# Macaron block with a state-space middle layer: y summed token-major, the tail by batches, the last expert weights held back, and one B-scaled token tile of each state moved to VectorE

### Which function is being tuned?

```python
x = x + 0.5 * ffn(layernorm(x))      # top-1 of 8 experts; FFN = 512
x = x + attn(layernorm(x))           # d_inner 256, d_state 16, 4-tap convolution, dt_rank 64
x = x + 0.5 * ffn(layernorm(x))      # the same weights again

def ffn(x):
    route = softmax(x @ router_w + router_b)
    # for the token's best expert e, times its probability:
    #   a, g = split(x @ w1[e]);  silu(a) * g @ w2[e]

def attn(x):
    xc, z = split(x @ W_in)
    xc = silu(conv(xc))
    dt_r, B, C = split(xc @ W_x)
    dt = softplus(dt_r @ W_dt + b_dt)
    # for each of 2 batches, 16 states s and 256 channels, over 1024 tokens t:
    #   h[t] = exp(dt[t] * A[s]) * h[t-1] + dt[t] * xc[t] * B[t, s]
    #   y[t] += h[t] * C[t, s]
    y = (y + xc * D_skip) * silu(z)
    return layernorm(y @ W_out) * ln_g + ln_b
```

### What does the change do?

The sum over states is built token-major: each product with C is added to PSUM by eight transposing passes with the product as the stationary matrix, and y, silu(z) and the gate follow that layout. The skip term enters as small products spread over the loop. Of the eight B-scaled tiles of a state, ScalarE makes seven and VectorE one. Since y is token-major, it is transposed back before the output product, in four chunks; the output's layer norm runs once for each batch. GpSimd adds ln_b after its last product of the loop and scales two token tiles of the tail in place of four. In the first expert layer the last three experts' weights are loaded only when the first five have landed and the third gather is there, and each copy of w1 waits for its own half of the weights. Cut to its core:

```diff
-    SPLIT = 5
+    EARLY_EXPERTS = 5
...
         TB = L // P
...
         xc = sb("xc", [P, NH, N])
-        silu_z = sb("silu_z", [P, NH, N])
+        silu_z = sb("silu_z", [P, NT, NH * P])
...
-        loaded_w = sem("loaded_w")
+        loaded_w = [sem("loaded_w_early"), sem("loaded_w_rest")]
+        experts_landed = sem("experts_landed")
...
+                if arrives:
+                    dve.wait_ge(experts_landed, e + 1)
...
             dve.wait_ge(f["tile_expert_ready"], 1)
-            dve.wait_ge(w1_signal, w1_count)
+            if not arrives:
+                dve.wait_ge(M["w1_again"], 16 * E)
...
-            keep_warm(12, 0)
-            pe.wait_ge(loaded_w, 16 * 2 * E)
+            keep_warm(24, 0)
...
                 for e in range(E):
-                    if e == SPLIT:
+                    if e == EARLY_EXPERTS:
                         store_rows(sp, FF[0])
-                    sp.dma_start(w1_sb[:, e * 2 * F:(e + 1) * 2 * F], w1[e]).then_inc(loaded_w, 16)
+                        sp.wait_ge(loaded_w[0], 32 * EARLY_EXPERTS)
+                        sp.sem_inc(experts_landed, EARLY_EXPERTS)
+                        sp.wait_ge(xs_loaded[2], 16)
+                    half = loaded_w[e >= EARLY_EXPERTS]
+                    sp.dma_start(w1_sb[:, e * 2 * F:(e + 1) * 2 * F], w1[e]).then_inc(half, 16)
                     sp.dma_start(w2_sb[:, e * FC * D:(e + 1) * FC * D].rearrange("p (c d) -> p c d", c=FC),
-                                 w2[e].rearrange("(c p) d -> p c d", p=P)).then_inc(loaded_w, 16)
+                                 w2[e].rearrange("(c p) d -> p c d", p=P)).then_inc(half, 16)
+                sp.wait_ge(loaded_w[1], 32 * (E - EARLY_EXPERTS))
+                sp.sem_inc(experts_landed, E - EARLY_EXPERTS)
...
-        y_bank = [two_banks(Y_AT + 2 * h) for h in range(NH)]
-        POOL_GROUP = NG - 1
+        y_bank = [two_banks(Y_AT + 2 * q) for q in range(CPB)]
+        yzT = xc
+        yzT_bank = [dBx_bank[0], dBx_bank[0], y_bank[0], y_bank[1]]
+        o_bank = [psum[:, (c + 2) % NC, :] for c in range(NC)]
+        SKIP_BEHIND = range(8, 8 + 2 * TB, 2)
...
                     pool.wait_ge(M["summed"], k - HC_RING + 1)
                 nc.gpsimd.tensor_tensor(hC[:, k % HC_RING, :], H[:, k % H_RING, :], C_sb[:, j % C_RING, :],
                                         ALU.mult).then_inc(M["hC_ready"], 1)
-                if k in PLUS_B:
-                    half = PLUS_B.index(k)
-                    rows = x_tok[:, half * NT // 2:(half + 1) * NT // 2, 0:D]
-                    pool.wait_ge(M["norm"]["xn_even"], len(XN_VECTOR))
...
-                    nc.gpsimd.tensor_tensor(rows, rows, ln_b_sb[:].unsqueeze(1).broadcast_to([P, NT // 2, D]),
-                                            ALU.add).then_inc(M["x_plus_b"], 1)
-            pool.wait_ge(M["out_norm"]["xn_even"], GROUP // 2 * (POOL_GROUP + 1))
-            pool.wait_ge(M["out_norm"]["xn_odd"], GROUP // 2 * (POOL_GROUP + 1))
-            pool_chain(pool, scale_rows(nc.gpsimd, POOL_GROUP))
-            pool_chain(pool, add_rows(nc.gpsimd, POOL_GROUP))
+            for b in range(B):
+                rows = x_tok[:, batch_tiles[b], 0:D]
+                nc.gpsimd.tensor_tensor(rows, rows, ln_b_sb[:].unsqueeze(1).broadcast_to([P, TB, D]),
+                                        ALU.add).then_inc(M["x_plus_b"], 1)
+            pool.wait_ge(M["x_plus_b"], B)
+            pool.wait_ge(M["out_norm"]["xn_even"], NT // 2)
+            pool.wait_ge(M["out_norm"]["xn_odd"], NT // 2)
+            pool_chain(pool, scale_rows(nc.gpsimd, POOL_TILES))
+            pool_chain(pool, add_rows(nc.gpsimd, POOL_TILES))
...
         def recurrence_vector(dve):
             def gate(g):
 
-                b, h = divmod(g, NH)
-                dve.wait_ge(M["summed"], KB * (b + 1) - NH + h + 1)
-                if b:
-                    nc.vector.scalar_tensor_tensor(out=y_bank[h], in0=xc[:, h, batch[b]], scalar=D_skip_sb[:, h:h + 1],
-                                                   in1=y_bank[h], op0=ALU.mult, op1=ALU.add
-                                                   ).then_inc(M["skip_added"], 1)
-                    dve.wait_ge(M["skip_added"], h + 1)
-                nc.vector.tensor_tensor(silu_z[:, h, batch[b]], y_bank[h], silu_z[:, h, batch[b]], ALU.mult
-                                        ).then_inc(M["yz_ready"], 1)
-
+                b, q = divmod(g, CPB)
+                dve.wait_ge(M["summed"], KB * (b + 1))
+                rows = silu_z[:, g * GROUP:(g + 1) * GROUP, :].rearrange("p j m -> p (j m)")
+                nc.vector.tensor_tensor(rows, y_bank[q], rows, ALU.mult).then_inc(M["yz_ready"], 1)
+
+            def scale_last(j):
+
+                b, s = PAIRS[j]
+                if b and not s:
+                    dve.wait_ge(M["dtxT_ready"], NC - 1)
+                if not s:
+                    dve.wait_ge(M["B_cols_ready"], b + 1)
+                if j >= SCALED_RING:
+                    dve.wait_ge(M["dBx_psum"], NH * (j - SCALED_RING + 1))
+                tile = b * TB + TB - 1
+                nc.vector.tensor_scalar(scaled[:, (j % SCALED_RING) * TB + TB - 1, :], dtxT[:, tile, :],
+                                        B_cols[:, tile, s:s + 1], None, ALU.mult).then_inc(M["scaled_dve"], 1)
+
+            dve.wait_ge(M["dtxT_dve"], 1)
+            scale_last(0)
+            scale_last(1)
             for k in range(K):
                 dve.wait_ge(M["dBx_psum"], k + 1)
                 dve.wait_ge(M["dA_ready"], k + 1)
@@ -892,30 +916,42 @@
                     c = CPB + LATE_DTX.index(k)
                     dve.wait_ge(M["dt_ready"], c + 1)
...
+                if k % NH and (k + 1) // NH + 1 < len(PAIRS):
+                    scale_last((k + 1) // NH + 1)
                 b, at = divmod(k, KB)
                 if b and at in (1, 2):
-                    gate((b - 1) * NH + at - 1)
+                    gate((b - 1) * CPB + at - 1)
...
-            for h in range(NH):
-                gate((B - 1) * NH + h)
-
-            norm_vector(dve, M["out_norm"], y_row, arrives=[(M["o_ready"], g + 1) for g in range(NG)])
-            dve.wait_ge(M["x_plus_b"], 2)
-            for g in range(POOL_GROUP):
-                dve.wait_ge(M["out_norm"]["xn_even"], GROUP // 2 * (g + 1))
-                dve.wait_ge(M["out_norm"]["xn_odd"], GROUP // 2 * (g + 1))
-                scaled_rows = scale_rows(nc.vector, g)
-            chain(dve, scaled_rows)
-            for g in range(POOL_GROUP):
-                added = add_rows(nc.vector, g)
-            chain(dve, added)
+            for q in range(CPB):
+                gate((B - 1) * CPB + q)
+
+            written = [(M["o_ready"], c + 1) for c in range(NC)]
+            norm = M["out_norm"]
+
+            def finish(b, own):
+
+                dve.wait_ge(norm["shift_ready"], b + 1)
+                for j in range(b * TB, (b + 1) * TB, 2):
+                    normalise_vector(norm, y_row, j)
+                dve.wait_ge(norm["xn_even"], TB // 2 * (b + 1))
+                dve.wait_ge(norm["xn_odd"], TB // 2 * (b + 1))
+                chain(dve, scale_rows(nc.vector, own))
+                dve.wait_ge(M["x_plus_b"], b + 1)
+                return add_rows(nc.vector, own)
+
+            norm_variance(dve, norm, y_row, written, batch_tiles[0])
+            norm_rstd(dve, norm, batch_tiles[0], 1)
+            finish(0, batch_tiles[0])
+            norm_variance(dve, norm, y_row, written, batch_tiles[1])
+            norm_rstd(dve, norm, batch_tiles[1], 2)
+            chain(dve, finish(1, slice(HALF, POOL_TILES.start)))
...
-            def scale(j, tiles=range(TB)):
+            def scale(j, tiles=range(ACT_TILES)):
 
...
-            def rows_out(b):
...
+            def hold_yzT(g):
+
+                act.wait_ge(M["yzT_psum"], g + 1)
+                nc.scalar.copy(yzT[:, :, chunk[g]].rearrange("p h (j t) -> p j h t", t=P),
+                               yzT_bank[g].rearrange("p (j h t) -> p j h t", j=GROUP, h=NH)
+                               ).then_inc(M["yzT_ready"], 1)
+
+            def rows_out(c):
+
+                act.wait_ge(M["o_psum"], c + 1)
+                nc.scalar.copy(y_tok[:, c * GROUP * D:(c + 1) * GROUP * D], o_bank[c]).then_inc(M["o_ready"], 1)
+
+            def finish(b):
+
+                deviation(act, M["out_norm"], batch_tiles[b], b + 1)
+                act.wait_ge(M["out_norm"]["shift_ready"], b + 1)
+                for j in range(b * TB + 1, (b + 1) * TB, 2):
+                    normalise_scalar(M["out_norm"], y_row, j)
...
             for j in range(1, len(PAIRS)):
-                decay(NH * j)
                 if NH * j - DECAY_RING in LATE_TURN:
                     late = LATE_TURN.index(NH * j - DECAY_RING)
                     hold_turned(CPB + late, dBx_bank[LATE_TURN[late] % SLOTS])
+                decay(NH * j)
                 decay(NH * j + 1)
                 if j + 1 < len(PAIRS):
                     scale(j + 1)
```

(171 more changed lines are left out.)

2 lines of the change are left out of this document (removed).

### Where does the old version spend its time?

The page is one execution under the profiler, slowest core; times in us unless marked ns, Lnnn a source line. Parts: engine busy times, 40 slices in busy tenths (PEclk is TensorE's granted clock), DMA queues, the critical chain, the costliest instruction groups (busy, mean ns, idle before and its releaser), DMA issues. The chain is left out here.

```text
span 473.1 us, 7517 instructions
## 1 busy us (share of the span) xinstructions
PE 412.8 (87%) x2516; PEld 316.5 (67%) x2516; DVE 327.6 (69%) x492; ACT 284.2 (60%) x546; POOL 265.7 (56%) x188
## 2 busy tenths in 40 slices
PE   8829989894999799995998999999993967998994
PEld 8829988894633565564565666656573966997894
DVE  4825455552997889993896998888878782545452
ACT  3104333331689999997999999999514404334340
POOL 3052566532010199993996999999902025555643
PEclk9787999997999999997999999999997798999999
DMA  7991211203000412231131422232144042111110
GB/s 234 301 266 26 46 34 42 46 24 104 9 3 6 137 44 90 90 103 75 44 116 64 134 89 89 91 127 97 44 163 193 2 97 47 35 46 36 41 30 28
DMA packets 25158, 38.98 MB, mean 82 GB/s; under 512 B 4449, under 2 KB 17314, under 8 KB 25122
## 3 DMA queue, kind: packets, MB, share of 16 engines
q1 hardware_dynamic: 22178, 32.38, 21.3%
q0 software_dynamic: 2944, 6.13, 5.5%
HBM read 33.19 MB, written 5.31 MB: 81 GB/s over the span
## 5 line engine op out<-in xcount | busy, mean ns | idle before, releaser
L789 POOL TENSOR_TENSOR w_sb<-phase,w_sb 128x1024 f32<-128x1024 f32 x63 | 153.3, 2462 | 17.4 <-DVE phase L876 16.8
L876 DVE TENSOR_TENSOR_SCAN phase<-phase,psum 128x1024 f32<-128x1024 f32 x64 | 144.3, 2278 | 25.9 <-PE psum L983 23.6
L998 PE MATMUL psum<-w_sb,ident 128*128 128x512 f32 x256 | 121.3, 598 | 0.0
L928 ACT ACTIVATE phase<-dtxT,B_cols 128x256 f32<-128x256 f32 x256 | 105.4, 493 | 5.1 <-PE psum L983 4.7
L634 PE MATMUL psum<-phase 128*128 128x128 f32 x736 | 93.8, 283 | 0.2 <-issue 0.2
L983 PEld LDWEIGHTS psum<-ident,phase 128*128 128x128 f32 x512 | 62.1, 145 | 43.2 <-issue 18.3
L634 PEld LDWEIGHTS psum<-phase 128*128 128x128 f32 x736 | 90.0, 200 | 0.5 <-issue 0.5
L983 PE MATMUL psum<-ident,phase 128*128 128x128 f32 x512 | 71.0, 281 | 8.4 <-ACT dtxT L830 6.5
L364 POOL DMA_INDIRECT phase<-token_rows,token_row x46 | 45.5, 990 | 55.1 <-DVE token_row L469 41.6
L938 ACT ACTIVATE phase<-dt,neg_A 128x1024 f32<-128x1024 f32 x64 | 69.9, 1134 | 0.0
L998 PEld LDWEIGHTS psum<-w_sb,ident 128*128 128x128 f32 x256 | 44.7, 194 | 32.8 <-issue 32.6
(11 more groups left out here) (170 smaller groups left out, 342.8 us busy)
## 6 DMA issues: line engine op xcount, KB each, us to landing
w_sb<-c_rows SPq DMA_DIRECT2D x32, 512.0 KB, 3.7
w_sb<-ffn_w SPq DMA_DIRECT2D x16, 512.0 KB, 7.2
token_rows<-x_tok SPq DMA_DIRECT2D x8, 264.0 KB, 4.9
w_sb<-ffn_w SPq DMA_DIRECT2D x8, 256.0 KB
x_tok<-attn_x SPq DMA_DIRECT2D x4, 256.0 KB, 4.2
x_tok<-x_rows SPq DMA_DIRECT2D x4, 256.0 KB, 3.7
phase<-token_rows,token_row POOLq DMA_INDIRECT x46
x_rows<-phase,token_row POOLq DMA_INDIRECT x23
```

Of the source, the lines that this page charges most:

```text
L789: nc.gpsimd.tensor_tensor(hC[:, k % HC_RING, :], H[:, k % H_RING, :], C_sb[:, j % C_RING, :], ALU.mult).then_inc(M["hC_ready"], 1)
L876: nc.vector.tensor_tensor_scan(H[:, k % H_RING, :], dA[:, k % DECAY_RING, :], dBx_bank[k % SLOTS], 0.0, ALU.mult, ALU.add).then_inc(M["sca ...
L928: nc.scalar.activation(scaled[:, (j % SCALED_RING) * TB + t, :], dtxT[:, tile, :], ACT.Copy, scale=B_cols[:, tile, s:s + 1]).then_inc(M["s ...
L998: mm = nc.tensor.matmul(psum[:, Y_AT + 2 * h + q, :], ident[:], hC[:, k % HC_RING, q * CH:(q + 1) * CH], start=b > 0 and s == 0, stop=s == ...
```

### What were the times without the change?

| what | us |
|---|---|
| time before, median of 3 runs (lowest to highest) | 474.23 (473.05 to 475.91) |
| the profiled execution's time | 475.18 |
| its span in the profile | 473.1 |
| TensorE matmuls busy | 412.8 (87%) |
| VectorE busy | 327.6 (69%) |
| ScalarE busy | 284.2 (60%) |
| GpSimd busy | 265.7 (56%) |
| one scan on VectorE, mean (64 of them, starting 165.1 to 341.7) | 2.28 |
| one product with C on GpSimd, mean, and with no wait between them | 2.46, 2.34 |
| one decay on ScalarE, mean | 1.13 |
| granted TensorE clock, mean; over 280 to 300 us; over 360 to 380 us | 0.944; 1.00; 0.68 |

### What was predicted before the run?

The prediction took VectorE to bind the scan units at 2.46 us, with GpSimd just below at 2.34. From 474.2 us it took 6 off the loop, 5 off the front and 4 off the tail: 459 us, range 450 to 467.

### Did it help?

Run time went up by 1.8%.

| | before | after |
|---|---|---|
| time, median of 10 runs each (lowest to highest), us | 474.39 (470.8 to 476.07) | 482.72 (478.82 to 485.4) |
| ratio after / before, 95% interval | | 1.0175 (1.014 to 1.0209) |
| span of the profiled execution, us | 473.1 | 482.4 |
| granted TensorE clock, mean of the span | 0.944 | 0.908 |

What follows compares the result with a forecast made beforehand.

Steps and rivals of the forecast that it cites:

- the loop: The recurrence's 64 scan units: 0.14 us saved on each would be 9 us, of which 6 us were counted.
- the tail: From the last scan to the second expert layer: fewer passes and overlapped layer norm, less added transposition and copy, save net 4 us.
- the front: First expert layer: first w1 copy starts near 30 us instead of 35.2, saving 5 us, all on the path.
- The price of one scale: In the scan loop, one B-scaled tile per two units on VectorE was estimated to cost 0.35 us.
- The steady state of the loop: Even part of the scans: a unit falls from 2.6 to 2.46 us, VectorE binding, TensorE at some 2.1.
- VectorE's late dt work: Dt operations among the scans that stay; with the waits for dtxT, they cut the counted gain from 9 to 6 us.
- The removed skip passes: After the last scan, two skip passes on VectorE go; part of a net 4 us gain.
- the drained backlog: After the last scan, TensorE's backlog of sixteen y-sum passes (7.03 us) mostly goes; part of a net 4 us gain.
- The road to the other side: Scan units take 2.85 us through lost TensorE clock or slowed GpSimd products, 16 us in all, ending near 481; slower: 0.04.

### Why was the prediction wrong?

The main cause of the slowdown is the B-scaled tile that moved to VectorE: in this layout and order it waits for whole products of GpSimd. With it back on ScalarE and the rest of the change kept, the kernel took 472.91 us instead of 482.72; with it alone put into the kernel before, that one took 481.73 instead of 474.78. And with the same instructions, each scale only issued one scan earlier, the changed kernel took 467.57 us. So it is not the amount of VectorE's work but when its scales meet GpSimd.

The forecast was 459 us: 6 off the loop, 5 off the front and 4 off the tail. Between the two profiles (473.1 and 482.4 us) the misses are 7.7 us in the loop, 3.6 ahead of its first scan, 2.6 in the front, 8.2 in the tail, and 2.3 in the second expert layer. The last was put at nothing; it took 106.9 us against 104.6, and no run isolates why.

- **The price of one scale was the term that failed.** The prediction estimated 0.35 us for the product by B of one 128x256 tile on VectorE. That is right for a scale that GpSimd hardly holds up (0.32 to 0.35 us in the trace). The 32 scales took 1.02 us in the mean. Each of the delayed ones ends about 0.15 us after the GpSimd product that ran when it started. Behind a scan, GpSimd's product mostly has about 0.4 us left, and the scale takes 0.56 us. Behind one of the six late dt operations (sums and products on dt that VectorE still does inside the loop), which itself reads two SBUF tensors and lets GpSimd's next product in as it ends, the scale waits for nearly that whole product: 2.45 us. The same happens twice ahead of the first scan, where GpSimd makes its two rounding-error products: 161.52 to 166.31 us for two scales. Eight scales of about 2.46 instead of 0.56 us are 15 us, with VectorE idle for only 4.5 us ahead of all its scans: nearly all of it is on the path. (With the scale back on ScalarE only 9.8 us of the time return, since ScalarE, full again, then sets 5.27 us for two units, where VectorE took 4.86.) The Trainium skill, SBUF — State Buffer, section "SBUF: two separate sides", says that VectorE and GpSimd share one pair of SBUF ports, given to one instruction for its whole length, and that a VectorE instruction in a two-port mode or with two SBUF inputs needs it; the traces agree, with the scale delayed in both kinds (2.45 us with a per-partition scalar, 2.58 us as a product of two tensors; that the first kind is in a two-port mode is inferred from its delay) and the scan, with one input in PSUM, at 2.27 us beside a running product.
- **The steady state of the loop was forecast well, in part by luck.** A unit fell from 2.6 to 2.43 us in the second batch (forecast 2.46), TensorE fell off the path, and VectorE had no gap (20.00 of 20 us over 300 to 320 us; ScalarE was as full). But two sizes were off against each other: a pair of scans takes 4.37 us and not twice 2.29, as they overlap, and a scale adds 0.49 us and not 0.35. Yet the loop as a whole went from 178.8 to 180.5 us instead of down by 6. The prediction did say that VectorE's late dt work stays; it did not see that this work would make the next scale dear. With the order changed the loop takes 164.2 us, so the expected gain was there, and more, and was eaten.
- **The two scales ahead of the first scan were not in the sum at all.** They stretch the part between the first convolution step and the first scan from 39.4 to 43.0 us; with the scale on ScalarE it is 39.4 again.
- **The front gained 2.4 us, not 5.** The prediction let the first copy of an expert's w1 start near 30 us, when five experts have landed, and took all of that as gain. The start came even earlier (25.95 us, 9.3 us ahead), and the first activation of an expert tile 5.9 us ahead. But it assumed that a lead at the first tile lasts. At tile 4 the lead is 2.6 us (47.2 against 49.8), and it is 2.7 at the last one. In between the held-back weights land beside the gathers, ScalarE waits 3.6 us twice, TensorE idles, and its granted clock is 0.50 over 40 to 44 us, where sixteen products take 3.62 us instead of 1.96; which share each has was not tried. Six profiles of kernels with this front reach the first convolution step between 120.8 and 124.6 us, so the 2.4 us are known only to about 2.
- **The tail grew by 4.2 us instead of shrinking by 4.** The removed skip passes and the drained backlog were read rightly, but their places were taken. The last y sums wait behind the transposition of the first batch and its copy, so that VectorE's first pass over y starts 4.4 us after the last scan, against 2.9 before. The second pass of the layer norm runs behind the first on VectorE: the last sum ends 25.5 us after the last scan, against 23.7. And TensorE's sixteen warming products (of the identity, only to keep it busy), which start only when the last tile is normalised, end 3.0 us behind VectorE's last sum (375.20 against 372.25) and 2.4 behind GpSimd's (372.83); in the kernel before they ended 0.5 us behind VectorE's. Taking those products away shortened the tail to 26.6 us and lengthened the second expert layer by 2.7 us (median 484.26 us), and one norm pass instead of two brought the kernel to 480.08 us.
- **The road to the other side was named with nearly the measured time (481 us) but with the wrong mechanism.** It had TensorE lose clock, or VectorE's scales slow GpSimd's products. Those products kept 2.48 us in the mean (2.46 before); it is VectorE that waited. The clock did fall (0.80 over 180 to 200 us, with TensorE busy 12.69 of 20 us), but with the scale on ScalarE and the same thin y sum TensorE is busy 17.06 us there and gets 1.00. And with the scale alone put into the kernel before, the clock there is 1.00 too, and the loop still grows from 178.8 to 182.9 us. So the lost clock followed from VectorE's waits. It was not what scans waited for: that is 4.5 us in all.

### What carries over to other kernels?

Before moving elementwise work to VectorE beside a busy GpSimd, price an instruction that reads only SBUF by the GpSimd instruction that it can meet, not by its own length; the scan here, with one of its inputs in PSUM, was not held. Where it must be there, put a scan or another instruction of that kind between any two that wait for GpSimd: here that order alone was worth 15 us of 483. It is no guarantee, as what counts is how much of GpSimd's instruction is left: in the kernel before with the scale alone, two scales behind a scan took 2.0 us. And price each removed wait at the end of its stage and not at its first tile.

### What did the runs show of the hardware that was not expected?

- A VectorE product of 256 columns took 0.32 us, 0.56 or 2.45 us with the same shapes, by where it fell against GpSimd's products of about 2.4 us; eight of 32 fell on the worst place, at the same places in each profile of a kernel with that order. Idle time ahead of it is 0.0 us in every case: the wait shows only as a longer instruction.
- Two VectorE instructions in a row that both read only SBUF do not keep GpSimd out: a GpSimd product whose record starts at 180.77 us, while the first of the two ran, ended at 184.12, 2.2 us after that first one (181.90), and only then did the second finish. Such a held product is long in the trace: in the kernel with the scales one scan earlier, GpSimd's three products from 179.60 us on take 8.21 us, one of them 3.2 us.
- Sixteen warming products started from a cold TensorE took 5.36 us; without them the next stage began 2.1 us sooner after the last scan, but its first sixteen transposes took 3.65 us instead of 1.94, the granted clock was 0.50 over 376 to 384 us instead of 0.74, and the gain was gone by the end.
